# Attribute products of a graph kernel's edge units, made for two units at a time with 64 contraction rows per PSUM bank

## What was changed

Two neighbouring units, an even one of 4 tiles and an odd one of 3, now have their attributes staged and turned in two pieces that hold half of each. Piece 0 holds two tiles of the even unit (its rows 0 to 63 once turned) and two of the odd unit (rows 64 to 127); piece 1 holds the other two of the even unit and the last one of the odd unit. Four products of 64 contraction rows then fill both units' banks: rows 0 to 63 go to the even unit's bank, rows 64 to 127 to the odd unit's, 256 columns each, and 128 for the last. The products move from each unit's own step to the odd steps, ahead of the one-hot products; the turn of the odd piece moves one step forward, behind the one-hot products of the unit before; ScalarE's eviction of the odd piece stands first in its step; and staging takes two ScalarE instructions a unit. The 32 rows of the last piece that nothing writes are cleared once.

```diff
 # TensorE
+                def attr_products(k, u):
+
+                    pe.wait_ge(B["attr"], k * PAIR_UNITS + u + 2)
+                    for h in range(2):
+                        for q, n in enumerate((2, 2 - h)):
+                            part = slice(q * P // 2, (q + 1) * P // 2)
+                            mm(banks[(u + q) % 3][:, h * 2 * D:(h * 2 + n) * D], attr_turned[h][part, :],
+                               edge_w[part, q * 2:q * 2 + n].rearrange("p j d -> p (j d)"), start=(h == 0), stop=False, skip_group_check=True)
+
                 def block_products(k, u):
 
                     b0, n = unit_tiles(u % DU)
-                    pe.wait_ge(B["attr"], k * PAIR_UNITS + u + 1)
-                    mm(banks[u % 3][:, 0:n * D], attr_turned[u % 2][0:n * DE, :], edge_w[0:n * DE, 0:n].rearrange("p j d -> p (j d)"),
-                       start=True, stop=False, skip_group_check=True)
                     pe.wait_ge(B["source"], k * PAIR_UNITS + u + 2)
...
-                        if u < PAIR_UNITS:
+                        if u < PAIR_UNITS and u % 2 == 0:
                             turn_attr(k, u)
                         if c is not None:
                             sums_of(k, c)
+                        if u < PAIR_UNITS and u % 2 == 1:
+                            attr_products(k, u - 1)
                         if 1 <= u <= PAIR_UNITS:
                             block_products(k, u - 1)
+                        if u < PAIR_UNITS and u % 2 == 0:
+                            turn_attr(k, u + 1)
                         if 2 <= u:
                             block_sums(k, u - 2)
 # ScalarE
-                    nc.scalar.activation(unit_attr[u % 2][:, 0:n * DE].rearrange("p (b c) -> p b c", c=DE),
-                                         landed[u // DU][:, b0:b0 + n, 0:DE].bitcast(F32), ACT.Copy).then_inc(B["staged"], 1)
+                    first = b0 - 4 * (u % 2)
+                    for q, n in enumerate((2, 2 - u % 2)):
+                        b = first + 4 * q + 2 * (u % 2)
+                        last = nc.scalar.activation(unit_attr[u % 2][:, q * 2 * DE:(q * 2 + n) * DE].rearrange("p (b c) -> p b c", c=DE),
+                                                    landed[u // DU][:, b:b + n, 0:DE].bitcast(F32), ACT.Copy)
+                    last.then_inc(B["staged"], 1)
...
                         c = chunk_of(u, chunks)
+                        if u < PAIR_UNITS and u % 2 == 1:
+                            take_attr(k, u)
                         if c is not None and (not last or c + 1 < chunks):
                             message(k, c + 1)
...
-                        if u < PAIR_UNITS:
+                        if u < PAIR_UNITS and u % 2 == 0:
                             take_attr(k, u)
                         if 1 <= u <= PAIR_UNITS:
                             block_message(k, u - 1)
 # VectorE, once
+                v.memset(attr_turned[1][P - DE:P, :], 0.0)
```

## What the kernel has to compute

```python
h = jnp.maximum(_layernorm(x, axis=-1), 0.0)
...
row, col = (edge_ids[0], edge_ids[1])
msg = jnp.concatenate((x[row], edge_attr), axis=1)        # [200000, 128 + 32]
msg = jax.nn.relu(msg @ W1 + b1)                          # W1: [160, 128]
n = x.shape[0]
sums = jax.ops.segment_sum(msg, col, num_segments=n)
cnt = jax.ops.segment_sum(jnp.ones((msg.shape[0],), msg.dtype), col, num_segments=n)
agg = sums / jnp.maximum(cnt, 1.0)[:, None]
out = jnp.concatenate((x, agg), axis=1)
return jax.nn.relu(out @ W2 + b2)
```

## The kernel as it stood

| what | value |
|---|---|
| median time of 3 runs | 2880.37 us (2876.05 to 2882.24) |
| profiled execution, its own time | 2876.3 us |
| its span in the profile | 2874.5 us |
| TensorE matmul busy | 2520.0 us, 88% |
| TensorE weight load busy | 2067.9 us, 72% |
| VectorE / ScalarE / GpSimd busy | 57% / 37% / 65% |
| mean granted TensorE clock | 0.959 of full speed |

### Its profile

The page is one execution under the profiler, slowest core; times in us unless marked ns, Lnnn a source line. Parts: engine busy times, 40 slices in busy tenths (PEclk is TensorE's granted clock), DMA queues, the critical chain, the costliest instruction groups (busy, mean ns, idle before and its releaser), DMA issues.

```text
span 2874.5 us, 54054 instructions
## 1 busy us (share of the span) xinstructions
PE 2520.0 (88%) x18926; PEld 2067.9 (72%) x18927; DVE 1638.2 (57%) x3096; ACT 1063.6 (37%) x3051; POOL 1874.8 (65%) x1751
## 2 busy tenths in 40 slices
PE   1757668899999997799999569999999999999997
PEld 0102447788877997688888548888888888888886
DVE  7889898788776554400000555555555555555556
ACT  6501313456666774300000123433333333433431
POOL 1862075588888777777777247766666666766671
PEclk9999599999999999889999869999999999999999
DMA  9201212132243543465666234333434333333432
GB/s 372 91 8 53 83 33 107 69 146 109 108 161 122 185 166 131 159 216 195 224 233 222 85 108 132 96 114 102 127 88 129 109 106 114 102 114 103 123 89 58
DMA packets 127284, 365.85 MB, mean 127 GB/s; under 512 B 36227, under 2 KB 79592, under 8 KB 120600
## 3 DMA queue, kind: packets, MB, share of 16 engines
q10 hardware_dynamic: 21792, 186.56, 16.9%
q0 software_dynamic: 58928, 89.45, 12.4%
q1 hardware_dynamic: 46377, 87.47, 8.6%
HBM read 230.80 MB, written 132.55 MB: 126 GB/s over the span
## 4 chain that ended last, share of the span: by engine, by line
PE 67%; DVE 18%; POOL 6%; issue 4%; DMA 2%; ACT 1%; DVEq 0%; POOLq 0%; ACTq 0%; SPq 0%
PE ps_feat L902 11%; PE ps_node L902 10%; PE ps_extra L1051 9%; PE ps_sum L1014 6%; DVE region_c L1734 4%; POOL permuted L662 4%; PE pre_banks L1005 4%; PE ps_node L1035 3%; PE ps_node L1039 3%; DVE region_c L1730 3%; PE ps_sum L1039 3%; PE ps_sum L1035 3%; PE ps_feat L1035 3%; PE ps_feat L1039 3%; PE pre_banks L890 3%
## 5 line engine op out<-in xcount | busy, mean ns | idle before, releaser
L644 POOL DMA_INDIRECT rows<-table,region_a x800 | 786.3, 983 | 424.6 <-issue 219.8
L662 POOL DMA_INDIRECT permuted<-rows_or_lows,slot_of_edge x768 | 866.8, 1129 | 273.8 <-issue 207.6
L902 PE MATMUL ps_node<-region_a,region_b 128*128 128x256 bf16 x3528 | 450.7, 273 | 1.8 <-ACT region_b L1145 1.8
L902 PE MATMUL ps_feat<-region_a,region_b 128*128 128x256 bf16 x3528 | 447.6, 274 | 0.0
L902 PEld LDWEIGHTS ps_feat<-region_a,region_b 128*128 128x128 bf16 x3528 | 342.8, 98 | 45.1
L902 PEld LDWEIGHTS ps_node<-region_a,region_b 128*128 128x128 bf16 x3528 | 341.2, 97 | 45.8 <-ACT region_b L1145 2.1
L1734 DVE TENSOR_TENSOR region_c<-iota_key,region_c 128x1568 bf16<-128x1568 f16 (+1 forms) x324 | 353.2, 1090 | 0.0
L1051 PE MATMUL ps_extra<-region_b 128*128 128x128 f32 x2352 | 318.2, 276 | 0.0
L1730 DVE TENSOR_TENSOR region_c<-iota_units,region_c 128x1024 bf16<-128x1024 bf16 x324 | 223.4, 689 | 137.9 <-PE ps_turn L890 90.3
L1051 PEld LDWEIGHTS ps_extra<-region_b 128*128 128x128 f32 x2352 | 289.6, 192 | 0.0
L1905 DVE TENSOR_SCALAR region_b<-rows_or_lows,consts 128x512 f32<-128x512 bf16 x336 | 166.6, 499 | 206.5 <-PE ps_node L1039 74.9
(11 more groups left out here) (256 smaller groups left out, 3949.9 us busy)
## 6 DMA issues: line engine op xcount, KB each, us to landing
counts<-region_a ACTq DMA_DIRECT2D x24, 3136.0 KB
region_a<-counts ACTq DMA_DIRECT2D x22, 3136.0 KB
rows_or_lows<-block_lows ACTq DMA_DIRECT2D x72, 448.0 KB, 4.1
permuted<-region_b SPq DMA_DIRECT2D x25, 833.0 KB, 23.5
region_a<-permuted SPq DMA_DIRECT2D x24, 833.0 KB
rows_or_lows<-edge_cols_in POOLq DMA_DIRECT2D x24, 544.0 KB, 4.6
region_a<-attr_t_in SPq DMA_DIRECT2D x50, 256.0 KB
rows<-table,region_a POOLq DMA_INDIRECT x800
```

The source lines that it names most:

```text
L644: nc.gpsimd.indirect_dma_start(rows[:, s, j * D:(j + 1) * D], None, tables[2], bass.IndirectOffsetOnAxis(ap=message_rows[:, c * TC + j:c * ...
L662: nc.gpsimd.indirect_dma_start(permuted, bass.IndirectOffsetOnAxis(ap=slot_of_edge[:, r * RT + k:r * RT + k + 1], axis=0), edge_rows_of[:, ...
L902: ins = mm(strip_bank(buf), parts[:, h, k], counts[buf][:, h], start=(h == 0 and k == 0), stop=(h == SB - 1 and k == PARTS - 1), skip_grou ...
```

## A guess before measuring

TensorE was taken to set the time alone until another engine takes over. 91 us saved, less 18 for waits and 3 more, gave 70 us off: 2810 us predicted, range 2785 to 2845.

## On the chip

Faster: a run takes 0.92% less time than it did.

The changed kernel takes 2851.12 us (2845.91 to 2861.14, 8 runs) against 2877.05 us before (2874.59 to 2882.24, 10 runs): ratio 0.9908, 95% interval 0.9895 to 0.9921, 26 us faster. The forecast was 2810 us in a range of 2785 to 2845. Direction right, size wrong: 26 us instead of 67.

The account below looks back on a forecast made before the run.

Parts of the forecast that it names:

- TensorE bounds the stage: Where the change acts, TensorE alone sets the time, busy 498.69 of 500 us, so columns taken off it shorten the kernel.
- The two halves overlap, 0.54 us saved a pair, 91 us: A pair's attribute products fall from 1.56 to about 1.02 us as row halves run side by side; 168 pairs, 91 us off.
- Waits of 10 to 25 us for the eviction of the odd piece: New products wait for ScalarE's eviction behind the previous unit's relu: 0.1 to 0.3 us lost in half the pairs.
- GpSimd, 3 to 5 us: GpSimd waits for others only 105 + 17 us in 1000; the shorter stage uses most, costing some 5 us, 3 in the sum.

## Looking back

### Why the prediction was right in direction and wrong in size

**The main cause.** The 64-row products do run side by side and save nearly what was forecast, about 84 of 91 us. About 32 us of that go back because TensorE pays for each change between 128-row and 64-row matmuls, outside the products' own time: with one more such group a pair, and no more work, the kernel takes 74 us more. About 14 us more go back because ScalarE's wait for a DMA at the end of the loop now reaches TensorE: with that DMA cut short the kernel takes 2836.70 instead of 2851.12 us. What is left, about 12 us, is a difference and no measurement. The forecast had nothing for the first, and 18 us for a wait of another kind in place of the second.

**TensorE bounds the stage.** Right. It was busy 498.69 of 500 us before and 494.50 after.

**The two halves overlap, 0.54 us saved a pair, 91 us.** Right, with the size slightly high. The two halves' matmuls start 7 ns apart. By start-to-start times the attribute products took 1.56 us a pair before and 1.06 after, 0.50 saved, times 168 pairs 84 us. The Trainium skill, "TensorE: Matmul & The Clock Gate", Part 3, tells of about 4 ns between the starts of matmuls on different row groups; this trace shows 7.

**The price of the form was read from one piece of the chain.** This is the step that failed: the term of 0.54 us a pair counts the products' own piece and puts the price of entering and leaving the 64-row form at nothing. A piece of 1.06 us for the chunks' 64-row products was taken as the whole price. The pieces around it were longer than their kind, and the chain of before had it too. Eight chunk-sum matmuls take 1.03 us right behind such products and 0.84 elsewhere:

```profile
1973.61 1.06 PE pre_banks L1005 x8
1974.67 1.03 PE ps_sum L1014 x8
...
2006.31 0.84 PE ps_sum L1014 x8
```

In the changed kernel the eight one-hot matmuls behind the new products take 1.09 us instead of 0.89. With the same products at full height in the same order they take 0.89 again. With one more 64-row group a pair, and no more work, the kernel takes 2924.95 us, 74 more, and 0.40 us for each group in the undisturbed part of the loop (the 8 pairs between its two turns of low bits, away from the loop's ends, where TensorE is always busy). The price of a group is thus its columns plus about 0.39 us, half of it outside its own piece: 0.50 - 0.19 = 0.31 us saved a pair. The undisturbed part of the loop bears this out: 55.36 us for 8 pairs at full height, 52.92 with 64 rows, 0.305 us a pair. The Trainium skill, "TensorEngine Tiling (Array Packing)", Key Properties, says that a change of tiling mode drains TensorE. The trace agrees in that each group costs about 0.1 us four times. It does not show a drain as such, and the runs do not tell it from weight loads that cannot run ahead across the change.

**Waits of 10 to 25 us for the eviction of the odd piece.** The size was met by luck; the place and the cause were others. No such wait shows in the undisturbed part of the loop, where TensorE never stands for ScalarE. The loss is at the turn of the loop. The changed order puts the second turn of the body ahead of chunk products that are ready, and TensorE takes its work in order; the turn needs ScalarE's staging, and ScalarE stands for a DMA of low bits that it issued 3.9 to 5.4 us before. In the kernel before ScalarE stood there as well (a load of low bits ended an idle time of 0.86 us then, of 0.96 after), and TensorE had other work queued. With that one turn put back the kernel takes 2838.92 us; with two of the four loads cut to 128 of 1792 columns 2836.70 us. A typical body is 89.56 us with the one and 89.51 with the other, so they are taken as one cause seen from both ends and are not added; no run has both.

**The clock was not in the sum.** Where TensorE runs dry for 1.0 to 2.5 us at the turn of the loop, the granted clock falls in some bodies to 1.2 GHz for 3.4 to 10.2 us, and in others with like gaps it does not. In the changed kernel a body of 90.0 us takes 94.2 that way, of which about 1.5 us are the longer gap itself. The changed kernel's profiled execution has one such stretch, the full-height version three, the one with an extra 64-row group three, the one with the loads spread over four steps five, the one with the groups joined four, the one with the turn put back two, and the one with short loads none. So putting the turn back did not cure it. The wider spread of the changed kernel's times, 2845.91 to 2861.14 us, fits a varying number of such stretches. The mean granted clock is 0.953 in its slowest run and 0.960 in that of 2845.91 us, which points the same way, but a run of 2847.48 us has 0.955, and only profiled executions show the clock by stretch, so that is not shown.

**GpSimd, 3 to 5 us.** It did not become the limit: its indirect DMAs still wait 76.6 us in 1000 for TensorE's products. No loss of TensorE was traced to it.

**What stays open.** The remaining 12 us or so are a difference of the other terms and not isolated. Much of them may be what the full-height version shows. Its undisturbed part takes 55.36 us and that of before 55.52, but the new order has half a pair of products less in it, 0.65 us. Like for like it is 0.5 us longer for 8 pairs, an estimate of 10 us for 168. The trace has it in the chunk sums (0.2 us more) and the one-hot products (0.35 us more); why these take longer was not tested.

### What to carry to other kernels

Price a small-height matmul group with its neighbours: compare what stands right behind it with the same work elsewhere, and count the changes of height, not only the columns. Place such groups next to each other: moving 4 of the chunks' groups a loop body beside the new ones gave 16 us more (2835.34 us). When work moves forward in the queue of the engine that sets the time, look at the loop's head and tail too, where the engine that feeds it may stand for a DMA.

### What the runs showed of the hardware that was not expected

- A group of 64-row f32 matmuls between 128-row ones costs about 0.39 us beyond its columns at the 2.4 GHz level, about 0.1 us at each of four places: ahead of it, after its first step, on leaving it, and after the first full-height matmul behind it (0.21 us between starts instead of 0.11, 0.32 instead of 0.22, 0.31 instead of 0.22, 0.21 instead of 0.11). Two groups side by side pay this once: joining two pairs of groups took the 8-pair part of the loop from 52.92 to 52.13 us.
- After an idle time of 1.98 us TensorE ran 6.8 us at half clock, and the body took 4.2 us more. After idle times of 1.06 and 1.08 us in the same execution it did not fall; with the turn put back it fell after 1.16 and 0.97 us. In a stage that is 99% busy, rare gaps can cost more than themselves.
- Issuing one of four dependent loads a step earlier made the stage slower: the second load took 6.12 us to land instead of 4.47 at the same loop head, and the kernel 2866 instead of 2851 us.
